# Who fills the block-diagonal operand of the attention sums: GpSimd in four copies, or ScalarE in eight pieces

## What was changed

GpSimd's `fill_diag` goes. ScalarE fills `diag` in eight pieces per tile: for each of the four groups, first the columns of sets 0 to 7, then those of sets 8 to 31, one or two pieces at a time in front of a ReLU B, at the even sets 4, 6, 8, 10, 12 and 14 of the next tile. For the last tile, DVE still copies two groups, and ScalarE copies the other two after the fourth tower job. The transposed weights are stored set by set: the transpose writes with a stride of 33 elements, and the copies read 33 elements in a row where they read with a stride of 32.

```diff
+    DIAG_FIRST = 2 * BSETS
+    DIAG_PIECES = 2 * GROUPS
...
-        normed_t = sb("normed_t", [P, FIELDS, TSETS])
+        normed_t = sb("normed_t", [P, TSETS, FIELDS])
...
+        TOWER_DIAG = 3
...
         @block.gpsimd
-            def fill_diag(T, groups=range(GROUPS)):
-                pool.wait_ge(weights_turned, T + 1)
-                wait(pool, final_filled, TBLOCKS * T)
...
-                for g in groups:
-                    q = slice(TSETS * g, TSETS * (g + 1))
-                    wait(pool, diag_ready, GROUPS * T + g - groups[0])
-                    nc.gpsimd.tensor_copy(diag[q, :, g, :], normed_t[q, :, :].rearrange("p i t -> p t i")).then_inc(
-                        diag_ready, 1)
...
-                if n % TBLOCKS == 2 and T >= 1:
-                    fill_diag(T - 1)
-                    pool.wait_ge(diag_ready, GROUPS * T)
                 set_columns(n)
...
-            fill_diag(TILES - 1, range(2, GROUPS))
...
             def softmax_turn(T):
                 dve.wait_ge(normed_ready, NORM_OPS * (T + 1))
-                wait(dve, diag_ready, GROUPS * T)
-                nc.vector.transpose(normed_t[:, :, :].rearrange("p i t -> p (i t)"),
-                                    normed[:, :, :].rearrange("p i j -> p (i j)")).then_inc(weights_turned, 1)
+                wait(dve, diag_ready, DIAG_PIECES * T)
+                nc.vector.transpose(normed_t[:, :, :].rearrange("p t i -> p i t"), normed[:, :, :]).then_inc(
+                    weights_turned, 1)
...
             for g in range(2):
                 q = slice(TSETS * g, TSETS * (g + 1))
-                nc.vector.tensor_copy(diag[q, :, g, :], normed_t[q, :, :].rearrange("p i t -> p t i")).then_inc(
-                    last_diag_ready, 1)
+                nc.vector.tensor_copy(diag[q, :, g, :], normed_t[q, :, :]).then_inc(last_diag_ready, 1)
...
         @block.scalar
+            def fill_diag(T, g, sets):
+
+                act.wait_ge(weights_turned, T + 1)
+                wait(act, final_filled, TBLOCKS * T)
+                q = slice(TSETS * g, TSETS * (g + 1))
+                nc.scalar.activation(diag[q, sets, g, :], normed_t[q, sets, :], ACT.Copy).then_inc(diag_ready, 1)
+
+            def diag_pieces(e):
+
+                T, t = e // TSETS - 1, e % TSETS - BSETS
+                if T < 0 or t < 0:
+                    return
+                if t < BSETS:
+                    for g in (t, t + 1):
+                        fill_diag(T, g, slice(0, DIAG_FIRST))
+                elif t < BSETS + 2 * GROUPS:
+                    fill_diag(T, (t - BSETS) // 2, slice(DIAG_FIRST, TSETS))
...
                 if t == 0 and T >= 1:
                     exponentials(T - 1)
+                diag_pieces(e)
                 relu("B", e)
                 relu("A", e + 1)
...
                 tower(job)
+                if job == TOWER_DIAG:
+                    for g in (2, 3):
+                        fill_diag(TILES - 1, g, slice(0, TSETS))
...
         @block.tensor
             def final(n, banks):
                 T = n // TBLOCKS
-                if n % TBLOCKS == 0:
-                    pe.wait_ge(diag_ready, GROUPS * (T + 1) - (2 if T == TILES - 1 else 0))
-                    if T == TILES - 1:
-                        pe.wait_ge(last_diag_ready, 2)
+                if n % TBLOCKS == 0 and T == TILES - 1:
+                    pe.wait_ge(diag_ready, DIAG_PIECES * T + 2)
+                    pe.wait_ge(last_diag_ready, 2)
+                elif n % TBLOCKS == 0:
+                    pe.wait_ge(diag_ready, DIAG_PIECES * T + GROUPS)
+                elif n % TBLOCKS == DIAG_FIRST // BSETS and T < TILES - 1:
+                    pe.wait_ge(diag_ready, DIAG_PIECES * (T + 1))
```

## What the kernel has to compute

```python
e = jnp.stack([tbl_f[ids[:, f]] for f in range(33)], axis=1)      # (1024, 33, 128)
row, col = np.triu_indices(33, k=1)                               # 528 pairs of fields
inner = e[:, row] * e[:, col]                                     # (1024, 528, 128)
fm = relu(einsum('bpd,ad->bpa', inner, attn_W) + attn_b)
scores = einsum('ba,bpa->bp', gnn_feature, fm)
attn = softmax(scores, axis=1)
attn_output = einsum('bp,bpd->bd', attn, inner) * 100.0
h = concatenate([gnn_feature, attn_output, gnn_feature], axis=1)
h = maximum(h @ W_top1 + b_top1, 0.0)
h = maximum(h @ W_top2 + b_top2, 0.0)
y = h @ W_top3
```

## Where the time went without the edit

| | |
|---|---|
| median of 3 runs (lowest, highest) | 1289.76 us (1288.33, 1290.39) |
| the profiled execution: its own time, its span | 1288.18 us, 1286.4 us |
| TensorE busy (matmuls), share of the span | 1252.0 us, 97% |
| DVE busy | 1063.3 us, 83% |
| ScalarE busy | 901.9 us, 70% |
| GpSimd busy | 657.9 us, 51% |
| mean granted clock of TensorE | 0.997 |
| chain that ended last | PE 85%, DVE 7%, issue 5%, ACT 3% |
| GpSimd copies into `diag` (L282) | 30 copies, 94.1 us, of one 2169 to 4105 ns |
| DVE transpose (L411) | 8, of one 1267 to 1278 ns |
| ScalarE, 128x1056 `high` (L492) | 254, mean 1077 ns |
| DVE copies into `diag` in the tail (L462) | 1079 and 2802 ns |
| tail: GpSimd copies into `diag` start; take | 1252.82 us; 5.77 us |
| tail: first sum matmul (L641) | 1259.41 us |

### One profiled run, no edit

The page is one execution under the profiler, slowest core; times in us unless marked ns, Lnnn a source line. Parts: engine busy times, 40 slices in busy tenths (PEclk is TensorE's granted clock), DMA queues, the critical chain, the costliest instruction groups (busy, mean ns, idle before and its releaser), DMA issues.

```text
span 1286.4 us, 22060 instructions
## 1 busy us (share of the span) xinstructions
PE 1252.0 (97%) x8902; PEld 887.1 (69%) x8902; DVE 1063.3 (83%) x726; ACT 901.9 (70%) x1004; POOL 657.9 (51%) x430
## 2 busy tenths in 40 slices
PE   7999999999999999999999999999999999999999
PEld 6666666777667776777667677677766677667766
DVE  5877789888988889888898889988898888988854
ACT  3777776777767777777767777677776777677752
POOL 7855449445565446745475543944546544662001
PEclk9999999999999999999999999999999999999999
DMA  3000000000000000000000000000000000000000
GB/s 95 26 17 17 13 14 18 15 13 17 9 20 18 13 14 11 22 14 17 17 9 20 16 13 15 16 14 17 17 9 18 15 13 16 9 18 9 1 1 1
DMA packets 10637, 20.77 MB, mean 16 GB/s; under 512 B 5029, under 2 KB 5802, under 8 KB 10538
## 3 DMA queue, kind: packets, MB, share of 16 engines
q0 software_dynamic: 8448, 17.32, 5.2%
q1 hardware_dynamic: 1946, 2.05, 0.5%
q10 hardware_dynamic: 144, 0.00, 0.0%
HBM read 19.34 MB, written 0.00 MB: 15 GB/s over the span
## 4 chain that ended last, share of the span: by engine, by line
PE 85%; DVE 7%; issue 5%; ACT 3%; DVEq 0%; POOL 0%; POOLq 0%
PE main_psum L588 32%; PE scores_psum L627 16%; PE main_psum L612 11%; PE main_psum L614 9%; PE main_psum L613 9%; PE main_psum L641 4%; DVE x L353 4%; DVE low L360 3%; PE main_psum L712 2%; PE main_psum L655 2%; ACT fm L484 2%; PE main_psum L663 1%; ACT weights L521 1%; DVE neg_max L385 0%; PE scores_psum L641 0%
## 5 line engine op out<-in xcount | busy, mean ns | idle before, releaser
L484 ACT ACTIVATE fm<-main_psum,attn_bias 128x1056 f32<-128x1056 f32 x512 | 583.3, 1142 | 315.0 <-PE main_psum L614 208.9
L353 DVE TENSOR_TENSOR x<-fields 128x2112 f32<-128x2112 f32 (+1 forms) x257 | 617.1, 2406 | 157.0 <-PE main_psum L588 151.4
L237 POOL DMA_INDIRECT emb<-table,index x256 | 492.4, 1923 | 69.5 <-issue 61.2
L588 PE MATMUL main_psum<-x,attn_w 128*128 128x352 f32 x1536 | 507.3, 466 | 9.4 <-ACT fm L484 7.7
L588 PEld LDWEIGHTS main_psum<-x,attn_w 128*128 128x128 f32 x1536 | 278.3, 189 | 129.0 <-ACT fm L484 10.2
L360 DVE TENSOR_TENSOR low<-x,high 128x1056 fp32r<-128x1056 f32 x254 | 333.9, 1354 | 4.5 <-ACT high L492 4.2
L612 PE MATMUL main_psum<-high,attn_w_high 128*128 128x352 f32 x762 | 290.1, 381 | 18.3 <-DVE low L360 17.4
L492 ACT ACTIVATE high<-x 128x1056 fp32r<-128x1056 f32 x254 | 273.5, 1077 | 19.9 <-DVE x L353 19.9
L627 PE MATMUL scores_psum<-fm,gnn_col 128*32 128x264 f32 x4096 | 254.4, 389 | 0.0
L614 PE MATMUL main_psum<-low,attn_w_high 128*128 128x352 f32 x762 | 248.3, 326 | 0.0
L613 PE MATMUL main_psum<-high,attn_w_low 128*128 128x352 f32 x762 | 247.7, 325 | 0.0
(11 more groups left out here) (60 smaller groups left out, 330.9 us busy)
## 6 DMA issues: line engine op xcount, KB each, us to landing
emb<-table,index POOLq DMA_INDIRECT x256, 3.6
w<-w_top SPq DMA_DIRECT2D x1, 768.0 KB, 4.6
gnn<-gnn_t SPq DMA_DIRECT2D x1, 512.0 KB, 3.6
w<-w_top SPq DMA_DIRECT2D x1, 512.0 KB, 5.7
ids_raw<-ids_cols SPq DMA_DIRECT2D x1, 132.0 KB, 2.3
last_emb<-table,index POOLq DMA_INDIRECT x8, 4.4
attn_w<-attn_w_t SPq DMA_DIRECT2D x1, 64.0 KB, 2.0
out<-result SPq DMA_DIRECT2D x4, 0.9 KB
```

The lines of the kernel that those rows point to most:

```text
L237: nc.gpsimd.indirect_dma_start(out=emb[:, n % EMB_RING, v, :], out_offset=None, in_=table, in_offset=bass.IndirectOffsetOnAxis(ap=index[:, ...
L353: nc.vector.tensor_tensor(to.rearrange("p (g k i) -> p g k i", g=rows, k=SHIFTS), left, right, ALU.mult).then_inc(product_ready, 1)
L484: nc.scalar.activation(fm[:, s % FM_RING, HALF * part:HALF * (part + 1)].rearrange("p (c n) -> p c n", c=3), main_psum[:, at:at + 3, 0:CHU ...
L588: last = nc.tensor.matmul(main_psum[:, at + c, 0:CHUNK], attn_w[:, :], x[:, s % X_RING, CHUNK * c:CHUNK * (c + 1)], start=True, stop=True)
```

## Measured

The kernel now needs 1.6% less time.

The changed kernel takes 1268.09 us (median of 5 runs, 1265.96 to 1268.2) against 1288.33 us before (5 runs, 1287.88 to 1290.39): 20.2 us less, ratio 0.9836, 95% interval 0.9824 to 0.9849. The profiled execution of the changed kernel has a span of 1266.3 us, 20.1 us less than that of before.

The account below looks back on a forecast made before the run. TensorE, 97% busy, was taken to set the pace, losing time where DVE is late with `low`; 1289.8 us less those 17.4 us, with ScalarE's pieces, transpose and tail adding nothing, gave 1272 us, range 1267 to 1280 us.

Parts of the forecast that it names:

- GpSimd's copies are what makes DVE late: Tile boundaries: two remainders take 6.21 us beside GpSimd's four copies, 2.42 us without; TensorE waits 17.4 us for `low` over the run.
- only the engine counted: Filling `diag`: the 17.4 us slowing goes with GpSimd's copies, if ScalarE's writes don't disturb DVE; no gain term for layout.
- the loss per tile boundary times seven: Tile boundaries: 2.4 us each by TensorE's waits, 2.7 us by pair lengths; seven make 17 to 19 us.
- The pieces fit into ScalarE's idle time: Before ReLU B: pieces of 0.39 and 0.84 us, 0.78 or 0.84 us per slot, fit about 1.40 us idle; path pays nothing.
- A microsecond more for the transpose is hidden: DVE's transpose: strided writes may lengthen its 1.27 us; a microsecond more costs TensorE nothing.
- DVE's slack: Tile boundary, before TensorE's wait for `low`: DVE was 3.8 us late before TensorE lost 0.5 us.
- The tail: After the last tile: gives nothing; TensorE is occupied by the tower's first eight jobs until 1259.4 us, when the operand is complete.

## Afterwards

### Why the prediction was right, and where it was not

**The main cause.** Before the change GpSimd's four copies per tile into the block-diagonal operand, reading with a stride of 32 elements, held up DVE (VectorE), whose products and remainders (`x` and `low`) then reached TensorE late. Taking the copies off GpSimd removed 17.0 of the 17.4 us that TensorE had waited for `low`, and 1288.3 us became 1268.1 us. With four GpSimd copies per tile of the same size and stride added to the changed kernel, whose result nobody uses, the time went back up to 1294.3 us.

**"GpSimd's copies are what makes DVE late" was right.** The prediction read it from remainders that took 6.21 us beside the copies and 2.42 us without. DVE's products and remainders take 40.6 us less in the changed kernel. The engines take turns by whole instructions: a remainder that takes 1.21 us alone takes 3.1 us beside a copy of 2.18 us.

**That only the engine counted was an incomplete reading.** The prediction gave the whole gain to the change of engine and nothing to the layout. With the layout alone, and GpSimd still copying, the kernel took 1270.4 us; with the engine alone 1271.2 us. Either half of the change takes nearly the whole gain, and the second adds 2 to 3 us. It was luck for the number that the halves do nearly the same: the engine alone gives what was forecast for the whole, 1272 us. The table held a hint: the shortest of GpSimd's copies took 2.17 us and the longest 4.11 us, so they waited too, and a turn costs DVE about one undisturbed copy. Read in a row, a copy takes 1.06 us; then four copies last 8.4 us and not 12.5 us, and end before the product that they used to catch.

**The size: 17.4 us forecast, 20.2 us measured.** The forecast of 1272 us lay 4.3 us above the measured 1268.1 us; 1.5 us of that is the time before, for which it took 1289.8 us, the median of three runs (of five it is 1288.3). The term that was mis-sized is the loss per tile boundary times seven. The prediction had 2.4 us by TensorE's waits and 2.7 us by the time from one pair of sets to the next, and took the total of the waits. By the pairs 2.7 us was right for five boundaries; in the other two the loss was 4.2 and 4.5 us. There TensorE's granted clock fell to 1.2 GHz for 3.4 us behind its wait of 1.9 us for `low`. In the kernel before, windows around one such wait (stretch, its length, TensorE's busy time and count, granted clock with 1.00 for 2.4 GHz, DMA share, GB/s) read

```profile
356.00:358.00 2.00, 1.61 (x6) 1.00 0.00 0
358.00:360.00 2.00, 0.52 (x3) 0.98 0.10 33
360.00:362.00 2.00, 2.00 (x9) 0.50 0.03 8
362.00:364.00 2.00, 2.00 (x14) 0.66 0.13 33
364.00:366.00 2.00, 2.00 (x11) 1.00 0.24 66
```

At the other five boundaries, the one of the prediction among them, the clock stayed at 2.4 GHz behind a wait of the same length; why these two differ is open. All boundaries together gave 22.3 us; the profiled execution of the changed kernel gave back 2.0 us at its start, before anything that was changed. Runs of either kernel scatter by 2 us, and in both the longer ones have the lower mean granted clock (before: 1289.3 to 1290.1 us at 0.996, 1287.4 to 1288.1 us at 0.997; after: 1267.8 to 1268.2 us at 0.999, 1266.0 us at 1.000). One stretch of 3.4 us at 1.2 GHz is 0.0013 of that mean, so by this estimate one stretch more or less is the size of the scatter; what brings one about is open.

**"The pieces fit into ScalarE's idle time" was right, and needed the cut.** The pieces took 0.42 and 0.88 us (forecast 0.39 and 0.84), one or two of them in 1.40 us of idle time, and no TensorE wait for a ReLU grew (7.7 us in all before, 7.6 us after). With whole copies, 2.2 us in such a slot, the kernel took 1275.1 us. And it needed the layout: with ScalarE filling the operand by strided reads the long pieces took 1.68 us, more than the idle time, and the kernel 3.1 us more, 2.1 us of it in pairs of sets with such a piece.

**"A microsecond more for the transpose is hidden" was right for this kernel and wrong as argued.** It did grow by 0.9 us, and in the changed kernel the pairs of sets behind it take what undisturbed ones take, 8.7 us. But the prediction took DVE's slack for 3.3 us, from 3.8 us of delay against 0.5 us of wait. That counted both remainders, where the first matmul that waited needed only the first. That remainder was late by 0.2 us from the product and 1.9 us of its own, 2.1 us, and the pair took 0.6 us more: the slack is 1.5 us, not 3.3. With the copies still there the longer transpose seems not to be free: in the changed kernel with four more GpSimd copies the first wait was 0.8 us longer than in the kernel before, seven times, and the kernel 5.5 us slower than before the change, although ScalarE filled the operand. The longer transpose is the likely cause, but no run separates it.

**The tail was read rightly.** The prediction let it give nothing. From the last scores to the end the two kernels differ by less than 0.1 us: the first sum matmul starts 14.0 us after them in both (1245.37 to 1259.41, 1225.31 to 1239.36), behind the tower's first eight jobs. It holds only with the new layout: ScalarE's two last copies take 2.2 us together, and with strided reads they took 4.1 us, TensorE waited, and the tail was 1.3 us longer.

**Not tried:** four ScalarE copies in place of eight spread over four slots, GpSimd copies that read in a row beside the shorter transpose, and the four added GpSimd copies beside the shorter transpose. Nor was a GpSimd instruction that only writes, which would tell whether the copy's read or its write holds DVE up. Whether the start of a run is tied to its clock was not tried either.

### What to carry to other kernels

An engine far from the bottleneck (GpSimd, 51% busy) can cost more time than its own work: where DVE worked on two tensors in SBUF and GpSimd copied inside SBUF, each waited here for the other's whole instruction. Price such a copy for DVE by the time it takes when nothing holds it up, make it short (read in a row), or give it to an engine with measured idle time in front of a known wait. Cut the work to the size of that idle time, and when a delay is compared with a slack, count it at the instruction that is waited for first.

### What the runs showed of the hardware

- GpSimd's copies in SBUF and DVE's instructions with two inputs in SBUF took turns by whole instructions: a remainder of 1.21 us took 3.1 us beside copies of 2.18 us and 2.1 us beside copies of 1.06 us. DVE instructions with one input in SBUF kept their 0.70 us. GpSimd's copy of 128x16 elements took 0.22 us at the shortest, 0.46 us at the median, and 2.04 us when it came behind a product. ScalarE's pieces slowed nothing: DVE's remainder stayed at 1.21 us (307.5 us for 254).
- Reading with a stride of 32 fp32 elements against reading in a row, for 32x1056 elements: GpSimd 2.17 and 1.06 us, ScalarE 2.03 and 1.09 us, DVE 1.07 and 0.70 us. The Trainium skill, "GPSIMD Engine Reference", section "7. Performance pitfalls for Q7 kernels", puts a read whose step is over 8 bytes at half as long again per element; this plain copy took twice as long, and the measurement decides.
- DVE's transpose of 128x1056 elements took 1.27 us writing in a row and 2.08 to 2.19 us writing with a stride of 33 elements.
- A TensorE wait of 1.9 us was followed by 1.2 GHz for 3.4 us in two boundaries of seven in the kernel before, and in one of seven with the four added copies; in the others not. Such a boundary was 1.4 us longer than the others.
